# Order of MAX8 and index search in VectorE's scan of a batched matching-pursuit kernel

## The edit

`scan` went through the tiles twice: four MAX8, the first and third behind a wait for ScalarE's scores, and then four searches. Now it goes through them in two pairs: wait for the scores of tiles 0 and 1, two MAX8, two searches, and the same for tiles 2 and 3. The operations, their operands and their number are the same; the generator `other` still gives one of its small operations behind each MAX8 and two behind each search.

```diff
-                first = []
-                for t in range(TILES):
-                    if t % 2 == 0:
-                        hold(dve, score_ready[s], 2 * (STEPS * r + k) + t // 2 + 1)
-                    first.append(step(v.max(out=top[s][:, t, :], in_=score[s][:, t, :])))
-                    if t == 0 and read is not None:
-                        all_picked(read)
-                    next(other, None)
-                for t in range(TILES):
-                    after(first[t])
-                    step(v.max_index(out=top_i[s][:, t, :], in_max=top[s][:, t, :], in_values=score[s][:, t, :]))
-                    next(other, None)
-                    next(other, None)
+                for t in range(0, TILES, 2):
+                    hold(dve, score_ready[s], 2 * (STEPS * r + k) + t // 2 + 1)
+                    first = []
+                    for u in (t, t + 1):
+                        first.append(step(v.max(out=top[s][:, u, :], in_=score[s][:, u, :])))
+                        if u == 0 and read is not None:
+                            all_picked(read)
+                        next(other, None)
+                    for u in (t, t + 1):
+                        after(first[u - t])
+                        step(v.max_index(out=top_i[s][:, u, :], in_max=top[s][:, u, :], in_values=score[s][:, u, :]))
+                        next(other, None)
+                        next(other, None)
                 for _ in other:
                     pass
```

## What the kernel has to compute

```python
for k in range(1, K_MAX + 1):                     # K_MAX = 5
    scores = jnp.abs(h * (~mask).astype(h.dtype)) # [B, 256]
    index = jnp.argmax(scores, axis=1).astype(jnp.int32)
    mask = mask.at[bidx, index].set(True)
    ...                                           # progressive Cholesky: w, w_corner, L
    I = jnp.concatenate([I, index[:, None]], axis=1)
    ...                                           # y, x_stack from two triangular solves
    beta = jnp.einsum('bk,bkn->bn', x_stack, G[I])
    h = h_bar - beta
```

## Baseline

| | before |
|---|---|
| median of 3 runs | 572.97 us (571.47 to 573.32) |
| time of the profiled execution | 575.3 us |
| span of the profile | 573.5 us |
| granted TensorE clock, mean of the span | 0.917 |
| TensorE matmul busy | 452.8 us (79%) |
| VectorE busy | 483.0 us (84%) |
| ScalarE busy | 310.7 us (54%) |
| GpSimd busy | 134.9 us (24%) |
| MAX8 of the scan, 160 | 63.6 us, 415 ns each |
| index search of the scan, 160 | 65.1 us, 419 ns each |

### One profiled run, no edit

The page is one execution under the profiler, slowest core; times in us unless marked ns, Lnnn a source line. Parts: engine busy times, 40 slices in busy tenths (PEclk is TensorE's granted clock), DMA queues, the critical chain, the costliest instruction groups (busy, mean ns, idle before and its releaser), DMA issues. The chain is left out here.

```text
span 573.5 us, 7787 instructions
## 1 busy us (share of the span) xinstructions
PE 452.8 (79%) x1778; PEld 317.3 (55%) x1778; DVE 483.0 (84%) x2477; ACT 310.7 (54%) x682; POOL 134.9 (24%) x148
## 2 busy tenths in 40 slices
PE   0099866897695968998998598989996446899985
PEld 0043753554594725466787444667794335677653
DVE  4482579989899999997999999997999998969960
ACT  3544456786456458855738759656523235354322
POOL 3000025523200353422002352530005443400000
PEclk9999996999787979998998899989998587989989
DMA  6979212999100137983120343230114121121223
GB/s 104 171 103 154 55 37 74 160 150 132 37 2 1 41 98 142 178 128 74 23 52 29 83 101 83 59 91 0 42 33 110 43 68 38 53 58 37 54 58 73
DMA packets 108189, 43.40 MB, mean 76 GB/s; under 512 B 103408, under 2 KB 103920, under 8 KB 108144
## 3 DMA queue, kind: packets, MB, share of 16 engines
q1 hardware_dynamic: 102000, 26.13, 27.5%
q0 software_dynamic: 6144, 16.79, 11.5%
HBM read 34.24 MB, written 8.65 MB: 75 GB/s over the span
## 5 line engine op out<-in xcount | busy, mean ns | idle before, releaser
L362 PE MATMUL h<-rows,diag 128*128 128x256 f32 x640 | 170.8, 429 | 68.3 <-ACT diag L599 66.3
L347 POOL DMA_INDIRECT rows<-gram,idx_u x128 | 130.4, 1018 | 366.2 <-DVEq L916 335.6
L362 PEld LDWEIGHTS h<-rows,diag 128*128 128x128 f32 x640 | 136.5, 217 | 105.0 <-issue 82.5
L599 ACT ACTIVATE diag<-ident,dx 128x128 f32<-128x128 f32 x320 | 96.8, 388 | 50.1 <-DVEq L1008 40.8
L929 DVE SCALAR_TENSOR_TENSOR junk<-mask,rows 128x256 bf16<-128x256 bf16 x320 | 114.1, 420 | 0.0
L590 ACT ACTIVATE score<-h 128x512 f32<-128x512 f32 x80 | 47.2, 595 | 110.4 <-PE h L362 96.7
L869 DVE MAX8 top<-score 128x8 f32<-128x256 f32 x160 | 63.6, 415 | 24.3 <-ACT score L590 23.5
L362 PE MATMUL h<-d_sb,z 128*128 128x256 f32 x256 | 62.9, 408 | 8.1 <-DVEq L860 7.1
L362 PEld LDWEIGHTS h<-d_sb,z 128*128 128x128 f32 x256 | 61.2, 329 | 9.7 <-issue 7.4
L875 DVE FIND_INDEX8 top_i<-top,score 128x8 uint32<-128x256 f32 x160 | 65.1, 419 | 0.0
L929 DVE SCALAR_TENSOR_TENSOR junk<-mask,h 128x256 bf16<-128x256 bf16 x160 | 65.0, 414 | 0.0
(11 more groups left out here) (138 smaller groups left out, 482.4 us busy)
## 6 DMA issues: line engine op xcount, KB each, us to landing
xa<-in_x SPq DMA_DIRECT2D x64, 128.0 KB, 5.0
out<-x SPq DMA_DIRECT2D x64, 128.0 KB, 2.7
xb<-in_x SPq DMA_DIRECT2D x42, 128.0 KB
rows<-gram,idx_u POOLq DMA_INDIRECT x128
xb<-in_x SPq DMA_DIRECT2D x14, 120.0 KB
rows<-in_x SPq DMA_DIRECT2D x6, 128.0 KB, 4.4
d_sb<-in_L_conv_dictionary SPq DMA_DIRECT2D x4, 128.0 KB, 4.0
gram<-coef_t SPq DMA_DIRECT2D x1, 256.0 KB, 2.1
```

The source lines that it names most:

```text
L347: pool.indirect_dma_start(out=rows[s][:, k, t, :], out_offset=None, in_=gram_dram[:, :], in_offset=bass.IndirectOffsetOnAxis(ap=idx_u[s][: ...
L362: return nc.tensor.matmul(dst, lhs, rhs, start=start, stop=stop, skip_group_check=skip)
L599: last = nc.scalar.activation(diag[s][:, t, j, :], ident[:, :], ACT.Copy, scale=dx[s][:, k, t, j:j + 1])
```

## Forecast, written ahead of the run

VectorE was taken to set the pace in the greedy steps, idled almost only by waits for ScalarE's scores. Filled waits 6 plus earlier dx 1 minus side-by-side price 3 gave 4 us less, 569.0 us, 8 in 10 between 564.5 and 572.8.

## On the chip

The edit saved 1.4% of the run time.

The changed kernel takes 564.97 us (561.99 to 565.53, 4 runs) beside 572.93 us of the kernel before: a ratio of 0.9855, 95% interval 0.9816 to 0.9894, so 8.3 us less (6.1 to 10.5). The profiled execution has a span of 563.7 us, 9.8 us shorter than the one before. Of these 9.8 us, 0.9 lie ahead of VectorE's first MAX8 (68.28 us before, 67.37 after), where the change does nothing. Its granted TensorE clock is 0.923 in the mean.

The account below looks back on a forecast made before the run.

Parts of the forecast that it names:

- Main cause: Greedy steps' scans: two searches, about 0.42 us each, move into VectorE's wait ahead of the third MAX8; about 6 us gained.
- The value of a filled wait: Ahead of the third MAX8: a wait gives back at most about 1.0 us, a short one only its own length.
- the long wait and the short one behind it: Second and third rounds: both lie around a gapless TensorE stretch, so the pair gives about 1.1 us, not 2.
- the price of small operations side by side: In the solve, dependent reciprocal and product stand adjacent: 0.1 us more for each of about 32 scans, 3 us.
- dx being ready earlier: dx behind four large operations, not five: ScalarE's diagonals start some 0.4 us earlier, shortening first-half waits by 1 us.
- The rival: Side-by-side operations cost 0.25 us in 32 scans, 8 us; TensorE swallows half the gain: 576 us; slower by over 0.3%: 0.09.

## Looking back

### Why the forecast had the right side and half the size

The forecast was 569.0 us, 4 us less, with a range of 564.5 to 572.8; the time is 564.97 us, inside the range at its lower end.

**Main cause, forecast rightly.** VectorE used to run four MAX8 and then four searches over four score tiles, while the scores of tiles 2 and 3 came later than those of tiles 0 and 1. It sat idle ahead of the third MAX8 with two searches ready to go. Doing the searches of tiles 0 and 1 in that wait is what makes the kernel faster: that reordering alone, with the small operations spaced as before, took 567.2 us beside 574.23 us (ratio 0.987), 7.5 us (6.3 to 8.7) of the 8.3. Moving only one search into the wait gave 4.9 us. Keeping the new order but waiting for all scores at once made the kernel 3.5 us slower than before, so the order doesn't pay without the wait to fill. In the traces, about 3 us of what the reordering gained came with a higher granted clock of TensorE in two updates, as told next, and the rest straight from the filled waits. Between the traces of the kernels before and after, VectorE's waits for scores fell from 23.5 to 11.3 us. The forecast read about ten waits and 15 us of them ahead of the third MAX8; the trace of the kernel before has 11, 16.8 us in all.

**The value of a filled wait, sized rightly; TensorE's clock, left out.** The forecast let a wait give back at most 1.0 us and summed to 6 us. That is what the traces show: with the order alone changed, the long wait for second scores in the fifth step of rounds 1, 2 and 3 fell from 2.5 to 1.6 us, 0.9 us each time, and with the whole change to between 1.37 and 1.47, 1.0 to 1.2 us each. That the long wait and the short one behind it pay together only once holds too: in rounds 1 and 2 the order alone gave 0.7 us each and the whole change 1.3 and 0.8 (1.1 forecast for each).

What went beyond the forecast lies in round 0 (3.5 us against 2) and in round 3 and the tail (3.2 against 1.8), and there the forecast had no term for TensorE's granted clock. In round 3 one update of 24 matmuls took 7.11 us at a granted clock of 0.76 before and 5.42 us at 1.00 after. This update started 7.08 us earlier than in the kernel before, the next one 8.78 us earlier, and VectorE's wait for the scores behind that fell from 2.67 to 0.57 us. In round 0 an update of 32 matmuls took 10.15 us before and 8.64 after. With the order alone changed the two updates were 1.7 and 1.3 us shorter. Its trace is 7.5 us ahead from the first MAX8 to the end, which leaves about 4.4 us for the filled waits; with the whole change 8.9 us less 1.7 and 1.5 leaves 5.7. These are estimates from single traces. By them the forecast's 6 us for the waits was somewhat high, and the missing clock term was worth about 3 us: that 6 us stands near the 7.5 us measured for the reordering is in part luck.

**The step that failed: the price of small operations side by side.** In the change a reciprocal and the product that needs it come directly behind each other. The forecast took 0.1 us for each of 32 scans, 3 us in all, as time added to the end, against a gain of 1 us from dx being ready earlier, so the spacing should have lost 2 us. The price is real. In 26 of the 32 places the pair stood directly side by side in the trace of the changed kernel, and its two operations, of which the second needs the first, started 0.20 us apart (280.66 and 280.86 in the last scan of round 1); two that are independent start 0.10 us apart, as here in the trace of the kernel before:

```profile
314.97 0.18 DVE L837 RECIPROCAL gn<-gn 128x4 f32<-128x4 f32 x1
315.07 0.20 DVE L838 TENSOR_SCALAR gn<-gn,b_eff 128x4 f32<-128x4 f32 x1
```

The Trainium skill, in "VectorE: DVE Perf Modes", section "The DRAIN you can't avoid", reports that eight copies took the same time with a semaphore behind each as with one behind the last. For operations of 0.15 to 0.2 us this trace differs: there the wait for the result adds about 0.1 us.

VectorE was indeed busy 2.2 us longer when only the spacing was changed (485.2 against 483.0 us). But that kernel was not slower: 573.19 beside 574.23 us, ratio 0.9986 (0.9969 to 1.0002). Its waits for scores shrank by 3.3 us (23.5 to 20.2), which gives back what the longer busy time takes. Rounds 1 and 2 show where the price went: it fell ahead of a wait whose end TensorE sets, and only shortened it. In round 1 of the kernel with only the spacing changed, VectorE's lead over the kernel before shrank from 2.04 to 1.49 us at the fourth step's second scan, about 0.15 us a scan, more than the 0.1 of the forecast. The first scores of the fifth step still came 2.01 us ahead, as TensorE had kept the lead with which the round began, and the wait for them was 0.60 us instead of 1.26. There the scores did not come sooner by an earlier dx. So the spacing was worth about 0.8 us (1.8 us gain to 0.1 us loss) instead of costing 2; this is the larger part of the 4 us that the forecast lacked, and the 1.5 us by which the order alone went beyond 6 us is the rest.

**The rival.** The way to the slower side, 8 us of price in 32 scans and half of the gain swallowed by TensorE, did not come, for the price was paid out of waits. Its second half did happen in rounds 1 and 2: in the fifth step of round 1 the first set's filled wait brought the changed kernel from 4.38 to 5.37 us ahead, and at the second set's second scores it was 4.39 us ahead again, as TensorE works without a gap between them (17.87 us in both traces). The three waits for scores in that step went from 1.26, 2.52 and 0.74 us to 0.71, 1.47 and 0.19 us, 2.1 us less in all; about 0.75 of it is VectorE coming later by the price, and the round got 1.3 us shorter.

"Perfetto Trace Analysis" in the Trainium skill, section "Optimization Strategy", advises to find the gaps of the engine one optimizes for and what it waits for there, and then to make that start sooner or end faster. The gaps of VectorE, busy 84% of the span, were the right place here, and so far this trace agrees: its waits for scores fell by 12.2 us and the span by 9.8. But the change didn't make the scores start sooner; it gave VectorE work to do meanwhile.

**What stays open.** The clock differs from trace to trace in round 0. The update of 32 matmuls behind the fourth step took 10.15 us at a granted clock of 0.70 before and 8.64 us at 0.82 after:

```profile
141.67:151.82 10.15, 10.15 (x32) 8.08 (x32) 8.93 (x55) 4.16 (x14) 4.07 (x4) 0.70 0.19 54
```

```profile
139.21:147.85 8.64, 8.64 (x32) 7.06 (x32) 8.35 (x53) 4.17 (x14) 4.07 (x4) 0.82 0.27 69
```

(Columns: stretch, its length, busy us of TensorE, its weight loads, VectorE, ScalarE and GpSimd, granted clock, DMA share, GB/s.) The two clock levels are 1.2 and 2.4 GHz, and 0.70 is a mixture with more of the lower. With the spacing alone changed the same update took 8.83 us and the round was 1.0 us shorter than before. So 1 to 1.5 of the 3.5 us of round 0 in these two traces is clock and not the reordering. The kernel before was profiled in an execution of 575.3 us, 2.4 us above its median, and whether it draws the lower clock there more often than the changed one was not tried.

In round 3 the clock goes with the order. The update of 24 matmuls took 5.42 us in the traces of all three kernels with two searches in the wait (the change twice, and the order alone), and 7.1 us in the other four (before, the spacing alone, one search moved, one wait for all scores). TensorE had been idle ahead of it for 1.9 to 2.4 us in the three and for 2.8 to 3.9 us in the four. That a shorter idle stretch brings the full clock there is not shown by these seven traces; elsewhere the clock did not go with the order, as in the kernel with one search moved, whose first update of 32 matmuls in round 1 took 7.14 us against 8.83 before. How much of the median gain of 8.3 us comes by way of the clock therefore stays open; in the traces it is about 3 us.

### What to carry to other kernels

When an engine waits in the middle of a pass for the second part of its data, order its work by parts, not by kinds of operation, so that all that the first part allows lies ahead of the wait. Count the small operations that travel along, with their pauses, as well as the large ones. A small cost added on the busiest engine ahead of a wait is paid out of that wait as long as another engine sets its end (2.2 us more busy time cost nothing here); charge it to the end only where no such wait follows. Before a gain in a trace is put down to a change, compare the granted clock of the updates that the engine waits for.

### What the runs showed of the hardware

- Two dependent small VectorE operations directly behind each other start 0.20 us apart and two independent ones 0.10 us apart; 26 such pairs and what surrounds them made VectorE's busy time 2.2 us longer, and the kernel no slower.
- Alternating MAX8 and search in pairs costs next to nothing per operation: 419 ns and 419 ns each in the changed kernel, 415 and 419 ns before.
- A single update of 32 matmuls took 8.64 to 10.15 us in traces of kernels that do the same TensorE work, with the granted clock of the stretch at 0.82 and 0.70. Another, of 24 matmuls, took 5.42 us at 1.00 and 7.11 at 0.76. A difference of one or two microseconds in one stage between two single traces need not be the change's.
